# Gated keys made by TensorE in the first attention, cross attention by pairs of tiles, and copy and exponent swapped in the grouped attention

## Chip, cores and metric

One core of one Trainium2 chip runs the whole program. The metric is device time in microseconds (us) for one execution, the median of several runs; lower is better.

## What is computed

Two decoder layers over x (32 sequences of 64 positions, 256 wide), each with a first attention-like part, a cross attention to ctx (32 x 64 x 64) and a feed-forward part. Three of the six parts are touched. Cut to those, with 16 heads of 16:

```python
# part 0: first attention (h = rms_norm(layernorm(x)))
q, k, v = split(h @ w_qkv);  q, k = rope(rms_norm(q)), rope(rms_norm(k))
gamma = sigmoid(silu(h @ gg_w1) @ gg_w2)                 # one gate for each position
w     = softmax(where(causal, q k^T * scale, -inf))
q_mem = (w * 0.9**(i - j) * gamma[j]) @ k                # decay and gate on the keys
attn  = w @ v                                            # then out projection, memory, FFN
# part 1: cross attention, causal
qp = layernorm(x) @ Wq.T;  k, v = split(ctx @ Wkv_expand.T)
x  = x + (softmax(causal(qp k^T / 4)) @ v) @ Wout.T
# part 4: grouped attention, 32 query heads of 8 on 8 key heads
x  = x + softmax(q k^T / sqrt(8)) @ v                    # q = layernorm(x), k = v = ctx
```

## The kernel before

The 2048 positions are 16 tiles of 128 (two sequences each). x stays in SBUF (X) through all parts. Each part is a block of five instruction streams written by hand (TensorE "pe", ScalarE "act", VectorE "dve", GpSimdE "pool", SyncE "sp"). An engine runs its stream in the order in which the loop at the end of each stream calls its helpers, and waits on semaphores; no scheduler moves anything. The loops are software pipelines: in step k the calls belong to tiles k to k+4.

**First attention** (`layer0_attention`). A tile goes through these helpers. `make_qkv` (PE, L518) writes q and k to one PSUM bank and v to the other. `bring_qkv` (ACT, L646) copies q and k out (L652), squares them from PSUM (L653) and copies v to `v_raw` (L654); `place_v` (ACT, L656) spreads v_raw into `vk`, where each head has its values, its gated keys and a one side by side, by four copies (L662). `rotary` (DVE, L749) ends the norm and rotation of q and k (L761). `turn_k` and `turn_q` (PE, L535, L541) turn them, `bring_k` (ACT, L664) copies the turned keys to `kbd` (L671), `score` (PE, L548) makes the scores, `shift` (DVE, L780) takes the largest off, `exponent` (ACT, L680) follows, `turn` (PE, L566) and `bring_probT` (ACT, L684, the copy is L687) turn the probabilities, and `mix_values` (PE, L576) multiplies them with vk. `gate_keys` (DVE, L763) computes gamma times the decay for each position (L767, L769) and writes the gated keys into vk by four scalings (L776). `turn_h` (PE, L496) of a later tile needs the PSUM bank that kbd was copied from, so it waits for `bring_k`. `tile_stats` for tiles 4 to 15 stands in DVE's step k = -2.

**Cross attention** (`layer0_cross`). The same shape with one tile at a time: `turn_zc` (PE), `bring_zc` (ACT), `make_kv` (PE, keys L1314, values L1319), `make_q` (PE, L1330), `bring_k`, `bring_q`, `bring_v` (ACT, the last L1427), score to mix_values as above, `turn_out` (PE, L1374), `bring_out` (ACT), `project` (PE, L1380), `add` (DVE, L1509). Beside it the expert weights are read from HBM and split in a high and a low half: `scale_raw` (DVE, L1514), `split_high` (ACT, L1454), the low half on POOL (L1281). The block ends for all engines together; the experts start after it.

**Grouped attention** (`layer1_grouped`). 32 units, half a tile's heads each; scores are double-buffered. PE's step n is turn(n), every second step turn_z, score(n+2), mix_values(n) (L2324). ACT's step n is bring_probT(n) (L2362), every second step bring_q, exponent(n+2) (L2357). DVE's is norm_x (L2385) every second step, shift(n+2) (L2391, L2394), norm(n) (L2402, L2407).

## Time and profile before

| | us |
|---|---|
| median of 3 runs | 1474.27 (1473.75 to 1480.48) |
| the profiled execution | 1469.92 |
| its span, first to last instruction | 1468.1 |
| first attention, mix of tile 0 to mix of tile 13 | 146.0 |
| cross attention, mix of tile 0 to mix of tile 15 | 130.2 |
| grouped attention, mix of unit 0 to that of unit 31 | 145.7 |

Over the span PE is busy 81%, DVE 62%, ACT 39%, POOL 33%. These shares are means over stages with different limits, so each stage is read by itself: its period, what each engine waits for in one period, and TensorE's granted clock, which is 1.00 (2.4 GHz) or 0.5 (1.2 GHz) at any moment and a mean over a stretch. In the timeline, "[0.33 <-DVE x]" says that the engine was idle 0.33 us just before, until DVE's work on x.

### The profile page before, as it was taken

The numbers are of one execution on the slowest core, as the hardware profiler recorded it, in microseconds if no ns is written. First come the engines' busy times: TensorE is split into PE (matmuls) and PEld (weight loads), VectorE is DVE, ScalarE is ACT, GpSimd is POOL, SyncE is SP. The second block draws the span as 40 slices with busy tenths as digits, with TensorE's granted clock in tenths as the row PEclk, the third lists the DMA queues.
The fourth block names the chain that finished last, engine by engine and source line by source line (L and its number), as shares of the span: only waits on it lengthen the run. The fifth ranks groups of instructions, "written<-read, shape, count | busy, mean of one in ns | idle before, by whom it ended". The sixth has DMA issues, their size and how long they took to land. (4 is left out here: it accounts for less than half of the span.)

```text
span 1468.1 us, 28166 instructions
## 1 busy us (share of the span) xinstructions
PE 1196.2 (81%) x10822; PEld 783.6 (53%) x10822; DVE 908.4 (62%) x1771; ACT 576.7 (39%) x1046; POOL 483.7 (33%) x439
## 2 busy tenths in 40 slices
PE   3788876698897788868999999999789788875655
PEld 1556653464664566644666666666455466652323
DVE  3788864524423455536748668666478776666886
ACT  2465654534422466623333324322123444443222
POOL 4766642223322133212232332232266400012332
PEclk9899996899999799969999999999899888886777
DMA  8000000000000122243122211221000000000000
GB/s 245 15 2 2 2 2 0 1 1 0 1 1 1 33 67 67 67 164 106 62 66 70 68 63 65 71 71 58 0 1 0 1 2 2 2 2 1 15 15 29
DMA packets 53987, 52.88 MB, mean 36 GB/s; under 512 B 27550, under 2 KB 39656, under 8 KB 53864
## 3 DMA queue, kind: packets, MB, share of 16 engines
q1 hardware_dynamic: 52728, 51.17, 11.4%
q8 instruction: 82, 1.34, 0.4%
q14 instruction: 41, 0.34, 0.1%
q10 hardware_dynamic: 1136, 0.03, 0.0%
HBM read 48.82 MB, written 2.36 MB: 35 GB/s over the span
## 5 line engine op out<-in xcount | busy, mean ns | idle before, releaser
L1643 POOL TENSOR_TENSOR moe_h_low<-moe_hid,moe_h_high 128x512 f16<-128x512 f32 x96 | 112.0, 1167 | 285.8 <-ACT moe_h_high L1767 285.8
L1762 ACT ACTIVATE moe_sg<-moe_slot_ps 128x512 f32<-128x512 f32 x96 | 57.2, 596 | 230.9 <-PE moe_slot_ps L1669 223.6
L1839 DVE SCALAR_TENSOR_TENSOR moe_tmp<-moe_slot_ps,moe_sg 128x512 f32<-128x512 f32 x96 | 66.2, 689 | 83.4 <-PE moe_slot_ps L1669 81.2
L1669 PE MATMUL moe_slot_ps<-moe_z_high,w_high 128*128 128x512 f16 x384 | 115.6, 383 | 0.0
L1669 PE MATMUL moe_slot_ps<-moe_z_high,w_low 128*128 128x512 f16 x384 | 115.1, 382 | 0.0
L1669 PE MATMUL moe_slot_ps<-moe_z_low,w_high 128*128 128x512 f16 x384 | 114.8, 381 | 0.0
L1677 PE MATMUL moe_out_ps<-w_high,moe_h_high 128*128 128x256 f16 (+1 forms) x384 | 105.2, 274 | 7.0 <-POOL moe_h_low L1643 7.0
L1677 PE MATMUL moe_out_ps<-w_high,moe_h_low 128*128 128x256 f16 (+1 forms) x384 | 105.2, 274 | 0.0
L1677 PE MATMUL moe_out_ps<-w_low,moe_h_high 128*128 128x256 f16 (+1 forms) x384 | 105.2, 274 | 0.0
L344 POOL TENSOR_TENSOR rr<-rr,cst 128x32 f32<-128x32 f32 x16 | 87.3, 5459 | 2.3
L1843 DVE TENSOR_TENSOR moe_hid<-moe_tmp,moe_wide_w 128x512 f32<-128x512 f32 x96 | 69.7, 726 | 24.0 <-issue 15.3
L1767 ACT ACTIVATE moe_h_high<-moe_hid 128x512 f16<-128x512 f32 x96 | 59.9, 624 | 28.1 <-DVE moe_hid L1843 28.0
L2491 POOL TENSOR_TENSOR q_rel<-q_val,q_scale 128x1024 f32<-128x1024 f32 x20 | 38.3, 1917 | 93.5 <-DVE q_scale L2618 93.5
L2357 ACT ACTIVATE g_prob<-g_prob 128x1024 f32<-128x1024 f32 x32 | 33.8, 1057 | 81.0 <-DVE g_prob L2394 81.0
L1669 PEld LDWEIGHTS moe_slot_ps<-moe_z_high,w_low 128*128 128x128 f16 (+1 forms) x384 | 37.9, 99 | 46.2 <-issue 1.7
L2391 DVE TENSOR_REDUCE g_best<-g_score_ps 128x16 f32<-128x1024 f32 x32 | 39.0, 1219 | 37.9 <-PE g_score_ps L2307 37.9
L1669 PEld LDWEIGHTS moe_slot_ps<-moe_z_low,w_high 128*128 128x128 f16 (+1 forms) x384 | 37.8, 98 | 46.0 <-issue 1.1
L1281 POOL TENSOR_TENSOR w_low<-x_up_raw,w_high 128x1536 f16<-128x1536 f32 x8 | 24.9, 3108 | 109.1 <-ACT w_high L1454 109.1
L2324 PE MATMUL g_out_ps<-g_vk,g_probT 128*64 128x18 f32 x1024 | 36.9, 215 | 25.9 <-ACT g_probT L2362 25.9
L2276 POOL TENSOR_TENSOR X<-X,g_mix 128x256 f32<-128x256 f32 x16 | 11.6, 724 | 140.6 <-DVEq L2409 140.6
L2324 PEld LDWEIGHTS g_out_ps<-g_vk,g_probT 128*64 128x64 f32 x1024 | 33.7, 142 | 41.4 <-ACT g_probT L2362 35.7
L2525 PE MATMUL q_gu_ps<-q_wgu,q_zT 128*128 128x512 bf16 x128 | 45.0, 515 | 12.3 <-DVE q_val L2605 11.1
(347 smaller groups left out, 3072.2 us busy)
## 6 DMA issues: line engine op xcount, KB each, us to landing
moe_wide_w<-moe_shared_weights SPq DMA_DIRECT2D x64, 192.0 KB, 2.7
moe_wide_w<-moe_shared_weights SPq DMA_DIRECT2D x64, 128.0 KB, 2.9
moe_wide_w<-moe_shared_weights SPq DMA_DIRECT2D x64, 64.0 KB, 2.7
x_up_raw<-in_L_ffn_w_dram SPq DMA_DIRECT2D x16, 192.0 KB, 2.9
x_up_raw<-in_L_ffn_v_dram SPq DMA_DIRECT2D x16, 192.0 KB, 3.5
x_down_raw<-in_L_ffn_w_dram SPq DMA_DIRECT2D x8, 384.0 KB, 4.8
X<-in_x_dram SPq DMA_DIRECT2D x4, 512.0 KB, 4.8
mem<-in_L_attn_mem_w_dram SPq DMA_DIRECT2D x2, 1024.0 KB
```

The source lines that it names most:

```text
L344: return pool.tensor_tensor(out, out, half, ALU.pow)
L1643: pool.tensor_tensor(h_low[:, k % 2, :], hid[:, k % 2, :], h_high[:, k % 2, :], ALU.subtract).then_inc(lows, 1)
L1669: i = nc.tensor.matmul(slot_ps[:, b, x, :], ws[:, c, x, chunk_at(n)], zs[:, g % 2, c, :], start=k == 0, stop=k == 3 * C - 1)
L1677: i = nc.tensor.matmul(out_ps[:, j, :], hs[:, b, j * P:(j + 1) * P], ws[:, bass.ds(n, 1), :].rearrange("p a d -> p (a d)"), start=first an ...
L1762: act.activation(sg[:, k % 2, :], slot_ps[:, k % 2, 0, :], ACT.Silu, scale=1 / W_SCALE).then_inc(silu, 1)
L1767: act.activation(h_high[:, k % 2, :], hid[:, k % 2, :], ACT.Copy).then_inc(highs, 1)
L1839: dve.scalar_tensor_tensor(tmp[:, b, :], slot_ps[:, b, 1, :], H_SCALE / W_SCALE, sg[:, b, :], ALU.mult, ALU.mult).then_inc(taken, 1)
L1843: dve.tensor_tensor(hid[:, b, :], tmp[:, b, :], wide_w[:, k % R, :], ALU.mult).then_inc(hids, 1)
L2324: i = nc.tensor.matmul(out_ps[halves[b], hp * 2 * W:(hp + 1) * 2 * W], probT[:, n % 2, hp, halves[b]], vk[:, n // 2, hp % KP, b, :, :].rea ...
L2391: dve.tensor_reduce(best[:, n % 2, :], score, AX.X, ALU.max)
L2491: pool.tensor_tensor(blocks(rel[:, r, :]), blocks(val[:, r, :]), wide(scale[:, r, 1, :]), ALU.mult).then_inc(rels, 1)
L2525: i = nc.tensor.matmul(gu_ps[:, x, a:a + 512], zT[:, c, j * P:(j + 1) * P], wgu[:, x, c, a:a + 512], start=c == 0, stop=c == C - 1)
```

## The change

**First attention.** `make_qkv` makes v transposed by halves: eight small matmuls place each head's values in the partitions where vk wants them, so that `bring_qkv` copies v from PSUM right into vk (two copies, L676) and `place_v` and v_raw go. The square is taken from the copied q and k in SBUF, after a drain, and has a semaphore of its own. The gate becomes a matrix: a constant diagonal with half the decay (`eye_k`) is scaled by one DVE instruction (`scale_eye`), PE multiplies the turned keys with it (`gate_keys`, four matmuls at the end of PE's step, into unused columns of out_ps), and ACT copies the result into vk (`bring_gated`, two copies at the end of ACT's step). vk has three buffers. The statistics of tiles 4 to 15 move up a step on DVE.

**Cross attention.** Queries and keys are made for two tiles at once, with 128 columns in place of 64, in odd and even steps by turns; x is normed and turned five tiles ahead; `project` moves behind the next tile's `turn`, and `exponent` moves ahead in ACT's step. The split of the expert weights takes three pieces for each pair of tiles, with the scale inside ACT's copy, the low half on DVE in place of POOL, and two buffers.

**Grouped attention.** On ACT the copy of turned probabilities comes first and `exponent(n+1)` follows it; before, `exponent(n+1)` stood ahead of that copy. On PE score(n+2) moves ahead of turn_z.

The diff, cut:

```diff
                 def make_qkv(t):
-                    for a, n in ((0, 512), (512, 256)):
+                    for c in range(C):
+                        nc.tensor.matmul(score_ps[:, 0, :], hT[:, t % 2, c, :], wqkv[:, c, 0:2 * D], start=c == 0, stop=c == C - 1)
+                    for b in range(2):
                         for c in range(C):
-                            i = nc.tensor.matmul(score_ps[:, a // 512, 0:n], hT[:, t % 2, c, :], wqkv[:, c, a:a + n], start=c == 0, stop=c == C - 1)
+                            for par in range(2):
+                                heads = wqkv[:, c, 2 * D:3 * D].rearrange("p (h r d) -> p r h d", r=2, d=HD)[:, par, :, :]
+                                i = nc.tensor.matmul(score_ps[par * S:(par + 1) * S, 1, b * P:(b + 1) * P].rearrange("p (h d) -> p h d", d=HD),
+                                                     hT[:, t % 2, c, b * S:(b + 1) * S], heads, start=c == 0, stop=c == C - 1, skip_group_check=True)
...
+                def gate_keys(t):
+                    pe.wait_ge(eyes, t + 1)
+                    if t:
+                        pe.wait_ge(gated, t)
+                    if t >= 2:
+                        pe.wait_ge(mixes, t - 1)
+                    for b in range(2):
...
+                            i = nc.tensor.matmul(out_ps[par * S:(par + 1) * S, b, BW:BW + P].rearrange("p (h d) -> p h d", d=HD), gate_eye[half, t % 2, :],
+                                                 keys_of[:, par, :, :], start=True, stop=True, skip_group_check=True)
...
                     act.activation(qk[:, t % 2, :], score_ps[:, 0, :], ACT.Copy)
-                    act.activation(sq[:, t % 2, :], score_ps[:, 0, :], ACT.Square, scale=HD ** -0.5)
-                    act.activation(v_raw[:, t % 2, :], score_ps[:, 1, 0:D], ACT.Copy).then_inc(qkv_in, 1)
...
+                    for par in range(2):
+                        half = slice(par * S, (par + 1) * S)
+                        i = act.activation(vk[half, t % VR, :, :, par, 0:HD], score_ps[half, 1, 0:D].rearrange("p (b h d) -> p b h d", b=2, d=HD), ACT.Copy)
+                    i.then_inc(qkv_in, 1)
+                    act.drain()
+                    act.activation(sq[:, t % 2, :], qk[:, t % 2, :], ACT.Square, scale=HD ** -0.5).then_inc(squared, 1)
...
-                def gate_keys(t):
...
+                def scale_eye(t):
                     dve.wait_ge(gammas, t + 1)
...
+                    dve.scalar_tensor_tensor(gate_eye[:, t % 2, :], K["eye_k"], gam[:, t % 2, 0:1], K["eye_k"], ALU.mult, ALU.add).then_inc(eyes, 1)
...
                     if 0 <= k + 2 < NT:
+                        scale_eye(k + 2)
                         rotary(k + 2)
-                        gate_keys(k + 2)
...
-                    if k == -2:
+                    if k == -3:
                         for g in range(1, NG):
                             dve.wait_ge(loaded[g], 16)
                         tile_stats(dve, Xt, st, mv, range(TG, NT)).then_inc(stats, 1)
```

```diff
+        AHEAD, FIRST = 5, 4
...
+                                i = nc.tensor.matmul(qk_ps[half, q * P:(q + 1) * P], wqT[:, c, q * QW:(q + 1) * QW], zT[:, p % 2 * PT:(p % 2 + 1) * PT, c, half],
+                                                     start=c == 0, stop=c == C - 1, skip_group_check=True)
...
+                for k in range(-AHEAD, NT + 1):
+                    if 0 <= k < NT:
                         turn(k)
+                    if k >= 1:
+                        project(k - 1)
                     if 0 <= k + 1 < NT:
                         score(k + 1)
+                    if k % 2 and 0 <= (k + 3) // PT < NP:
+                        make_q((k + 3) // PT)
+                    if k % 2 == 0 and 0 <= (k + 2) // PT < NP:
+                        make_k((k + 2) // PT)
...
+                        act.activation(high, raw, ACT.Copy, scale=W_SCALE).then_inc(highs, 1)
...
+                        i = dve.scalar_tensor_tensor(low, raw, W_SCALE, high, ALU.mult, ALU.subtract)
...
                 exponent(0)
-                exponent(1)
                 for n in range(NU):
                     bring_probT(n)
+                    if n + 1 < NU:
+                        exponent(n + 1)
                     if n % 2 and n // 2 + 2 < NT:
                         bring_q(n // 2 + 2)
-                    if n + 2 < NU:
-                        exponent(n + 2)
```

How the order on the engines moves, at the three places on which the prediction rests:

ACT, one step of the first attention. Before:

```order
L634 ACTIVATE hT<-hk_ps 128x256
L687 ACTIVATE probT<-probT_ps 128x1024
L638 ACTIVATE gate_t<-gq_ps 64x128
L682 ACTIVATE prob<-prob 128x1024
L644 ACTIVATE gam<-gq_ps 128x1
L662 ACTIVATE vk<-v_raw 64x8x16 x4
L652 ACTIVATE qk<-score_ps 128x512
L653 ACTIVATE sq<-score_ps 128x512
L654 ACTIVATE v_raw<-score_ps 128x256
L691 ACTIVATE mixT<-probT_ps 128x512
L671 ACTIVATE kbd<-hk_ps,tab 128x4x64 x2
L678 ACTIVATE qT<-gq_ps 128x256
```

The same step in the changed kernel:

```order
L654 ACTIVATE hT<-hk_ps 128x256
L710 ACTIVATE probT<-probT_ps 128x1024
L658 ACTIVATE gate_t<-gq_ps 64x128
L705 ACTIVATE prob<-prob 128x1024
L664 ACTIVATE gam<-gq_ps 128x1
L673 ACTIVATE qk<-score_ps 128x512
L676 ACTIVATE vk<-score_ps 64x16x16 x2
L679 ACTIVATE sq<-qk 128x512
L714 ACTIVATE mixT<-probT_ps 128x512
L694 ACTIVATE kbd<-hk_ps,tab 128x4x64 x2
L701 ACTIVATE qT<-gq_ps 128x256
L685 ACTIVATE vk<-out_ps 64x16x16 x2
```

Four copies ahead of qk are gone; between qk and kbd one copy of v has become two, and two more stand behind qT.

PE, one step of the cross attention (an odd one, with the queries of a pair) in the changed kernel; in an even step L1338 `x_qk_ps<-x_cT,x_wkT 64x128 x8` stands in the place of L1329:

```order
L1372 MATMUL x_probT_ps<-tab,x_prob 128x128 x8
L1398 MATMUL x_turn_ps<-x_woutT,x_aoT 128x256 x2
L1355 MATMUL x_score_ps<-causal_b,ident_b 128x512 x2
L1363 MATMUL x_score_ps<-x_kbd,x_qT 64x128 x16
L1329 MATMUL x_qk_ps<-x_zT,x_wqT 64x128 x16
L1316 MATMUL x_turn_ps<-tab,x_z 128x128 x2
L1317 MATMUL x_turn_ps<-tab,ctx 64x128
L1381 MATMUL x_out_ps<-x_vk,x_probT 64x34 x16
L1348 MATMUL x_v_ps<-x_wvT,x_cT 64x128 x4
L1392 MATMUL x_turn_ps<-tab,x_mix 128x128 x2
```

Before, every step had 8 key matmuls and 16 query matmuls of 64 columns, and `project` (128x256 x2) was its last work, ahead of the next `turn`.

ACT in the grouped attention, from the first exponents on. Before:

```order
L2357 ACTIVATE g_prob<-g_prob 128x1024 [waits att_shifted] x2
L2362 ACTIVATE g_probT<-g_probT_ps 128x1024 [waits att_mixed,att_turned]
L2357 ACTIVATE g_prob<-g_prob 128x1024 [waits att_shifted]
L2362 ACTIVATE g_probT<-g_probT_ps 128x1024 [waits att_mixed,att_turned]
L2353 ACTIVATE g_qT<-g_turn_ps 128x256 [waits att_scores,g1_zturned]
```

Changed:

```order
L2381 ACTIVATE g_prob<-g_prob 128x1024 [waits att_shifted]
L2386 ACTIVATE g_probT<-g_probT_ps 128x1024 [waits att_mixed,att_turned]
L2381 ACTIVATE g_prob<-g_prob 128x1024 [waits att_shifted]
L2386 ACTIVATE g_probT<-g_probT_ps 128x1024 [waits att_mixed,att_turned]
L2381 ACTIVATE g_prob<-g_prob 128x1024 [waits att_shifted]
L2377 ACTIVATE g_qT<-g_turn_ps 128x256 [waits att_scores,g1_zturned]
```

Between two copies still stands one exponent, but of an earlier unit: the copy of unit n is followed by the exponent of n+1, where it was that of n+2.

## Rows read from the trace of the kernel before

**Rows 1.** Three stretches: us, busy PE, PEld, DVE, ACT, POOL (instructions), clock, DMA, GB/s.

```profile
57.79:203.81 146.02, 120.52 (x1644) 87.88 (x1646) 122.96 (x244) 88.97 (x207) 94.07 (x53) 1.00 0.01 2
501.78:631.97 130.19, 112.89 (x1990) 86.89 (x1989) 70.54 (x104) 84.10 (x158) 33.13 (x14) 0.99 0.24 66
1171.10:1316.80 145.70, 120.95 (x1957) 91.75 (x1958) 95.67 (x135) 64.55 (x75) 10.87 (x15) 0.87 0.01 2
```

**Rows 2.** Timeline of one tile of the first attention, all engines.

```profile
126.65 2.85 PE L524 MATMUL score_ps<-wqkv,hT 128*128 128x512 f32 x8
...
129.52 0.69 DVE L761 TENSOR_TENSOR turned_qk<-turned_qk,rr 128x512 f32<-128x512 f32 x1
129.53 0.60 ACT L652 ACTIVATE qk<-score_ps 128x512 f32<-128x512 f32 x1 [1.42 <-PE score_ps L524]
130.03 0.59 ACT L653 ACTIVATE sq<-score_ps 128x512 f32<-128x512 f32 x1
...
130.50 0.39 ACT L654 ACTIVATE v_raw<-score_ps 128x256 f32<-128x256 f32 x1
130.65 1.96 DVE L776 TENSOR_SCALAR vk<-turned_qk,gam 64x128 f32<-64x128 f32 x4
...
130.77 0.62 ACT L691 ACTIVATE mixT<-probT_ps 128x512 f32<-128x512 f32 x1
...
131.41 0.84 ACT L671 ACTIVATE kbd<-hk_ps,tab 128x256 f32<-128x256 f32 x2
...
132.40 0.41 PE L502 MATMUL hk_ps<-tab,h 128*128 128x128 f32 x2 [0.98 <-ACT kbd L671]
...
134.20 0.86 PEld L573 LDWEIGHTS probT_ps<-tab,prob 128*128 128x128 f32 x8 [0.17 <-issue]
...
134.34 1.22 DVE L783 TENSOR_REDUCE best<-score_ps 128x16 f32<-128x1024 f32 x1 [0.26 <-PE score_ps L562]
...
136.50 1.16 PE L584 MATMUL out_ps<-vk,probT 128*64 128x66 f32 x32 [0.62 <-ACT probT L687]
```

**Rows 3.** Timeline of the first attention's start: the statistics of tiles 4 to 15.

```profile
37.48 4.02 DVE L333 BATCH_NORM_STATS2 st<-X 128x6 f32<-128x256 f32 x12
```

**Rows 4.** Timeline of one tile of the cross attention.

```profile
537.17 0.54 PEld L1314 LDWEIGHTS x_vk_ps<-x_cT,x_wkT 64*64 64x64 f32 x16
...
537.63 0.42 PEld L1319 LDWEIGHTS x_vk_ps<-x_wvT,x_cT 64*64 64x64 f32 x8
...
539.07 0.44 PE L1374 MATMUL x_turn_ps<-tab,x_mix 128*128 128x128 f32 x2 [0.77 <-DVEq L1505]
539.44 1.01 PEld L1330 LDWEIGHTS x_q_ps<-x_zT,x_wqT 128*64 128x64 f32 x32 [0.17 <-issue]
...
539.83 0.78 ACT L1427 ACTIVATE x_vk<-x_vk_ps 64x256 f32<-64x256 f32 x2
...
540.63 1.06 ACT L1438 ACTIVATE x_prob<-x_prob 128x1024 f32<-128x1024 f32 x1
```

**Rows 5.** Timeline of the cross attention's start and of its end.

```profile
482.54 0.74 DVE L1485 TENSOR_SCALAR x_z<-X,x_mv,x_rstd 128x256 f32<-128x256 f32 x2 [5.23 <-POOL x_rstd L344]
...
491.08 1.23 DVE L1490 TENSOR_REDUCE x_best<-x_score_ps 128x16 f32<-128x1024 f32 x1 [2.11 <-PE x_score_ps L1345]
...
637.24 1.64 POOL L1281 TENSOR_TENSOR w_low<-x_down_raw,w_high 128x768 f16<-128x768 f32 x1
```

**Rows 6.** Busy time as in rows 1, two pairs of units of the grouped attention.

```profile
1226.91:1236.61 9.70, 8.14 (x128) 6.00 (x124) 6.50 (x10) 4.21 (x5) 0.72 (x1) 0.82 0.01 2
1236.61:1245.03 8.42, 6.91 (x132) 5.31 (x128) 6.51 (x10) 4.21 (x5) 0.72 (x1) 1.00 0.01 2
```

**Rows 7.** Timeline of one unit of the grouped attention.

```profile
1236.73 1.06 ACT L2357 ACTIVATE g_prob<-g_prob 128x1024 f32<-128x1024 f32 x1 [3.50 <-DVE g_prob L2394]
...
1237.69 1.01 ACT L2362 ACTIVATE g_probT<-g_probT_ps 128x1024 f32<-128x1024 f32 x1
...
1238.75 1.11 PE L2324 MATMUL g_out_ps<-g_vk,g_probT 128*64 128x18 f32 x32 [1.31 <-ACT g_probT L2362]
```

More of the change, by code:

```diff
@@ L614, in _ @@
                         turn_q(k + 2)
+                        gate_keys(k + 2)
             @block.scalar
@@ L713, in _ @@
                         bring_q(k + 2)
+                        bring_gated(k + 2)
             @block.vector
@@ L1274, in _ @@
                     pool.sem_clear(sem)
-                for n, some in enumerate((slice(0, PT), slice(PT, NT))):
+                for n, some in enumerate((slice(0, FIRST), slice(FIRST, NT))):
                     pool.wait_ge(stats, 2 + n + 1)
                     power(pool, rstd[:, some], mv[:, some, 1], cst[:, 1, some], cst[:, 0, some]).then_inc(rstds, 1)
-                for it in range(NP):
-                    pool.wait_ge(highs, it + 1)
-                    for raw, (high, low) in parts(it):
-                        pool.tensor_tensor(low, raw, high, ALU.subtract)
-                    pool.drain().then_inc(split, 1)
             @block.tensor
@@ L1457, in _ @@
                 act.wait_ge(framed, 2)
-                for k in range(-2, NT):
+                for k in range(-AHEAD, NT):
                     if k >= 0:
                         bring_probT(k)
-                    if k + 2 < NT:
-                        bring_zc(k + 2)
-                    if k >= 0 and k % PT == 1:
-                        split_high(k // PT)
-                    if k + 2 < NT:
-                        bring_k(k + 2)
+                    if k % 2 and 0 <= (k + 3) // PT < NP:
+                        bring_q((k + 3) // PT)
+                    if k % 2 == 0 and 0 <= (k + 2) // PT < NP:
+                        bring_k((k + 2) // PT)
+                    if k + AHEAD < NT:
+                        bring_zc(k + AHEAD)
+                    if 0 <= k + 1 < NT:
+                        exponent(k + 1)
+                    if 0 <= k + 2 < NT:
+                        bring_v(k + 2)
@@ L1509, in add, with split_low @@
                     dve.tensor_tensor(Xt[:, t, :], Xt[:, t, :], turn_ps[:, 0:D], ALU.add).then_inc(added, 1)
[L1511 to L1521 removed]
+                def split_low(k):
+                    for it, n in share(k):
+                        dve.wait_ge(highs, it * (C + 1) + n + 1)
+                        raw, (high, low) = parts(it, n)
+                        i = dve.scalar_tensor_tensor(low, raw, W_SCALE, high, ALU.mult, ALU.subtract)
+                        if n == C:
+                            i.then_inc(split, 1)
+                for k in range(-AHEAD, NT + 1):
+                    if k >= 1:
+                        add(k - 1)
+                    if k + AHEAD < NT:
+                        norm_x(k + AHEAD)
+                    if k + AHEAD == FIRST - 1:
+                        tile_stats(dve, Xt, st, mv, range(FIRST, NT)).then_inc(stats, 1)
                     if 0 <= k + 1 < NT:
                         shift(k + 1)
+                    if 0 <= k < NT:
+                        norm(k)
                     if k >= 0:
[L1525 to L1529 removed]
+                        split_low(k - 1)
                 dve.drain()
```

257 lines of the change are left out of this document (115 added, 142 removed).

## The prediction

> **What bounds the kernel now.** I read the windows of the three stages first, then one period of each in the timeline, asking which wait ends last.
>
> In the first attention a tile takes 11.23 us (146.02 over 13 tiles) [rows 1]. PE and DVE are both busy for some 83% of it, so the shares do not say which one sets the period; the waits do [rows 2]. DVE is done and waits 0.26 us for scores. PE waits 0.98 us at L502 for ACT's kbd, and 0.62 us at L584 for ACT's copy. ACT waits 1.42 us at L652 for PE's projection L524, and from 129.53 on has no gap until kbd starts at 131.41. The loop is thus PE (scores, turn, mix, projection), then ACT (qk, sq, v_raw, mixT, kbd), then PE. DVE's rotation ends at 130.21 and the turned keys need some 0.6 us more, so kbd could start about 0.5 us sooner if ACT were free.
>
> In the cross attention a tile takes 8.68 us (130.19 over 15), of which PE is busy 7.53 (112.89 over 15) [rows 1]: PE is nearly the bound, and the 1.15 us of idle time holds waits such as the 0.77 us for the mix at L1374 [rows 4].
>
> In the grouped attention a pair of units takes 8.42 us at full clock and 9.70 where the clock is 0.82 [rows 6]; over all 15.5 pairs it is 9.40 on average, at a mean clock of 0.87 [rows 1]. PE's busy time at full clock is 6.91 a pair, DVE's 6.51 and ACT's 4.21 [rows 6]: no engine fills the period. ACT waits 3.50 us for DVE ahead of an exponent, and behind it in ACT's queue stands the copy L2362, on which PE then waits 1.31 us at L2324 [rows 7].
>
> **First attention, +12 us.** Off DVE go the four scalings L776 (1.96 us) and two tiny ones; one small instruction comes. DVE only waits longer for scores: worth 0, as the loop does not pass there. `place_v` goes from ACT ahead of L652, where ACT waits 1.42 us anyway: 0. The new `gate_keys` of PE fills part of the 0.98 us at L502, and `bring_gated` on ACT comes after qT, ahead of the copy of probabilities, for which PE is late anyway: 0 each. If that cover went, they would cost some 0.4 and 0.8 us a tile.
>
> What is on the loop is ACT's stretch from L652 to L671, now 1.88 us. After the change it is qk 0.50 (start to start), two half copies 0.80, drain and square 0.05 + 0.47, mixT 0.64 (130.77 to 131.41): 2.46 us [rows 2], so +0.58. The 0.80 is from the same form in the cross attention, 539.83 to 540.63 [rows 4], where the two copies do not overlap. The Trainium skill (ScalarE: Activation LUTs, What ACT_TABLE_LOAD costs) says that back-to-back ACTIVATEs overlap by about 93 ns; by that the stretch would be 0.18 us shorter and the sum 2 us lower, and the row decides against it here. Squares come later by this, but DVE, which takes them, now idles.
>
> `make_qkv` trades two matmuls of 128x256 for eight of half width and 128 columns, 16 instructions. If the halves run side by side as in L1319, where eight issue in 0.42 us [rows 4], they take 0.84 us, against a third of 2.85, 0.95: no change. If one after the other, 2.85 us over 3072 columns is 0.93 ns a column, 0.12 us each, 1.9 us in all: +0.95. A change of shape costs 0.17 us where PE goes from score to turn (134.20) [rows 2], and two such are new. I take +0.1, near the side-by-side end, since L1319 has the same halves. So +0.68 a tile, 13 times: +9.
>
> At the start the statistics (4.02 us, and some 1 for the aggregation) [rows 3] now stand ahead of tile 1's gate product, so that its projection comes 5 us later; they leave the place ahead of the first shift, which gives most of it back. I take +3 (0 to +5). Bounds for this stage: +2 (ACT hides half) to +24 (halves one after the other: 1.63 x 13 + 3).
>
> **Cross attention, -14 us.** Keys and queries of a tile issue in 0.54 + 1.01 = 1.55 us now [rows 4]. For a pair there are 48 instructions of twice the columns; at L1319's 0.0525 us that is 2.52, 1.26 a tile: -0.29. One after the other (0.12 us) it is 2.88 a tile, +1.33. `project` moved behind `turn`, with its copy made long before, and the early exponent take PE's wait for exponents; the wait at L1374 stays for some 0.5 us, for only the values stand between mix and it. Period 7.53 - 0.29 + 0.5 = 7.74, 0.94 less, 15 times: -14. The last five steps have no new tile to turn: -3. ACT (84.10 over 15, 5.6 a tile) and DVE (4.7) have room for the split pieces: three ACT copies less two, three DVE subtractions of some 1.0 us for a pair less two scalings, about +0.8 us a tile on DVE. POOL's last low half ended at 638.88 and held the stage; it goes: -1.
>
> The start pays: the first maximum came 8.5 us after the first z (491.08 less 482.54) [rows 5], and now waits for statistics of twelve tiles and the norm of tile 4: +4 (+2 to +7). Sum -14, bounds -20 and +14 (halves one after the other: (7.53 + 1.33 + 0.5 - 8.68) x 15 + 4).
>
> **Grouped attention, -37 us.** With the copy first, it starts when PE's transposes end, and PE's mix finds it ready. The loop that is left, transposes, copy 1.01, exponent 1.06 and back, is about 3.3 us [rows 2, 7] (the transposes by the 0.86 of eight weight loads, and some 0.4 estimated for handing over), under the 3.5 that PE (6.91 a pair) and DVE (6.51 and some 0.5 of drains) need. So 7.0 a pair at full clock. With PE waiting hardly at all, I expect the full clock to stay, as in both other stages, 1.00 and 0.99 with PE busy 83% and 87% [rows 1]. 15.5 x 7.0 = 108.5 against 145.7: -37. If the clock dips as now, a pair goes from 9.40 to about 8.2 (DVE's half does not stretch): -19. Late next is DVE.
>
> **Sum.** +12 - 14 - 37 = -39. Against the profiled execution's 1469.92 that is 1431; the median of the runs stands 4.35 above it. I name 1433, between 1431 and 1435.
>
> **Rivals.**
> (1) *The clock goes on dipping in the grouped stage.* For it: the pattern at full clock has PE busy 6.91 of 8.42 and still dips, and mix is 32 short instructions [rows 6, 7]. Against it: the wait of 1.31 goes. 1433 + 18 = 1451. The Trainium skill (TensorE: Matmul & The Clock Gate, A second HAM failure mode: psum-queue depth-cycling) tells of a clock that swings because of small gaps between groups of matmuls; no run here shows it yet for gaps this short.
> (2) *DVE sets the first attention.* Then 1.96 for L776 and an estimated 0.15 net for the tiny ones, 2.1 us a tile, come off in place of +9: 1433 - 39 + 3 = 1397. Against it: DVE's 0.26 us wait.
> (3) *The half-width matmuls run one after the other.* +24 and +14 in place of +12 and -14: 1473, no change. Against it: L1319, eight in 0.42.
> (4) *Slower: the clock falls in the first attention.* Place: PE there, which now waits longer between groups (the tile grows by 0.68 while PE's work grows by some 0.5). PE is busy 9.27 us a tile (120.52 over 13) [rows 1], of which some 8 lie on the loop; at 1.2 GHz they double, +8 a tile, +104 if always. It decides where the lower level holds for over 38% of the stage (39/104); at 55%, +57: 1490. Against it: 1.00 throughout, with waits of 0.98 now.
> (5) *A part does not take effect*, such as a wait that blocks PE five tiles ahead in the cross attention: its -14 is lost, 1447; inside the range.
>
> **Chances.** Forecast with (5) 0.68, (1) 0.16, (2) 0.05, (3) 0.06, (4) 0.05. The range takes in the forecast's own bounds (attention +2 to +24, cross down to -20, hence 1417 to 1447) and (1): 1414 to 1460; about 0.18 is outside. A measurement of this kernel tells some 0.5% (7 us) from no change. Faster: forecast, (1), (2), 0.89, and I add 0.01 from the low side of (3); no change 0.05 from (3); slower 0.05.
>
> **What would show it.** First attention: a tile takes 11.8 to 12.0 us, ACT has no gap from qk to kbd and that stretch is near 2.46; DVE waits 1.5 us or more for scores. Wrong if the tile is under 11.2. Cross: 7.6 to 7.9 us a tile, no POOL work at the end; a start some 4 us longer. Grouped: 7.0 us a pair, clock 1.00, PE's wait at mix under 0.3; wrong if DVE still waits over 1 us a pair for scores, or the clock is under 0.95.

## The result and the profile after

The changed kernel takes 1429.47 us (median of 4 runs, 1427.36 to 1434.98) against 1474.39 (4 runs): the ratio is 0.9692, with a 95% interval of 0.9654 to 0.9730. The profiled execution took 1428.19, its span is 1426.2 at a mean clock of 0.921 (before 1469.92, 1468.1 and 0.91).

To see where 41.9 us of span went, I cut both traces at the first and the last maximum of scores (VectorE's reduction) of each attention:

| stretch | before | after | change | term of the sum |
|---|---|---|---|---|
| start to first maximum | 43.46 | 48.30 | +4.84 | +3 |
| first attention, 15 gaps | 169.93 | 179.01 | +9.08 | +9 |
| to the first maximum of the cross attention | 277.69 | 281.17 | +3.48 | +4 |
| cross attention, 15 gaps | 132.25 | 119.24 | -13.01 | -14 and -3 |
| to the first maximum of the grouped attention | 540.77 | 536.46 | -4.31 | -1 |
| grouped attention, 31 gaps | 142.90 | 106.42 | -36.48 | -37 |
| to the end | 161.10 | 155.60 | -5.50 | none |

The three stages as in [rows 1] (us, busy PE, PEld, DVE, ACT, POOL with instructions, granted clock, DMA, GB/s; mix of tile 0 to that of tile 13, 0 to 15, unit 0 to 31):

```profile
61.51:217.71 156.20, 126.29 (x1880) 89.14 (x1893) 96.33 (x179) 89.35 (x194) 93.34 (x53) 1.00 0.01 2
519.41:634.51 115.10, 105.60 (x1583) 83.45 (x1596) 75.86 (x106) 76.96 (x137) 0.00 (x0) 0.96 0.24 63
1170.07:1277.12 107.05, 103.45 (x1928) 80.42 (x1929) 95.71 (x135) 64.79 (x76) 10.88 (x15) 1.00 0.01 3
```

A tile of the first attention takes 156.20 / 13 = 12.02 us, one of the cross attention 115.10 / 15 = 7.67, a pair of grouped units 107.05 / 15.5 = 6.91 at a clock of 1.00. Before, it was 11.23, 8.68 and 9.40 at 0.87.

One tile of the first attention in the timeline (start, us, engine, line, names; in brackets the idle time just before), the counterpart of [rows 2]:

```profile
147.16 1.98 PE L524 MATMUL score_ps<-wqkv,hT 128*128 128x512 f32 x4
...
150.21 0.60 ACT L673 ACTIVATE qk<-score_ps 128x512 f32<-128x512 f32 x1 [2.78 <-PE score_ps L529]
...
150.71 0.78 ACT L676 ACTIVATE vk<-score_ps 64x256 f32<-64x256 f32 x2
...
151.56 0.63 ACT L679 ACTIVATE sq<-qk 128x512 f32<-128x512 f32 x1
...
152.22 0.60 ACT L714 ACTIVATE mixT<-probT_ps 128x512 f32<-128x512 f32 x1
...
152.71 0.83 ACT L694 ACTIVATE kbd<-hk_ps,tab 128x256 f32<-128x256 f32 x2
...
153.31 0.35 DVE L759 TENSOR_SCALAR h<-z,rstd 128x256 f32<-128x256 f32 x1
...
153.69 0.41 PE L503 MATMUL hk_ps<-tab,h 128*128 128x128 f32 x2 [1.28 <-DVE h L759]
...
155.63 1.22 DVE L794 TENSOR_REDUCE best<-score_ps 128x16 f32<-128x1024 f32 x1 [1.97 <-PE score_ps L582]
```

From qk (150.21) to kbd (152.71) ScalarE has no gap, and the stretch is 2.50 in place of 1.88. From the projection's start (147.16) to qk it is 3.05 in place of 2.88 (126.65 to 129.53). VectorE waits 1.97 us for scores where it waited 0.26. L503 (TensorE's turn of h) starts 0.15 us after kbd ends at 153.54. The row of L503 names VectorE's h as what ended TensorE's wait; an experiment below shows that this name misleads.

One tile of the cross attention, against [rows 4]:

```profile
566.85 1.05 ACT L1459 ACTIVATE x_prob<-x_prob 128x1024 f32<-128x1024 f32 x1
...
567.67 0.44 PE L1392 MATMUL x_turn_ps<-tab,x_mix 128*128 128x128 f32 x2 [0.32 <-DVEq L1527]
...
569.05 1.13 PE L1398 MATMUL x_turn_ps<-x_woutT,x_aoT 128*128 128x256 f32 x4
...
570.23 0.38 PE L1355 MATMUL x_score_ps<-causal_b,ident_b 128*128 128x512 bf16 x1
```

The exponent (566.85) is now done at 567.90, before the turn of the mix ends, and the output projection (569.05) stands behind the next tile's turn.

One unit of the grouped attention, against [rows 7]:

```profile
1245.44 1.02 ACT L2386 ACTIVATE g_probT<-g_probT_ps 128x1024 f32<-128x1024 f32 x1 [1.46 <-PE g_probT_ps L2340]
...
1246.36 1.05 ACT L2381 ACTIVATE g_prob<-g_prob 128x1024 f32<-128x1024 f32 x1
...
1246.52 1.11 PE L2348 MATMUL g_out_ps<-g_vk,g_probT 128*64 128x18 f32 x32
1246.84 1.21 DVE L2414 TENSOR_REDUCE g_best<-g_score_ps 128x16 f32<-128x1024 f32 x1
...
1248.69 1.02 ACT L2386 ACTIVATE g_probT<-g_probT_ps 128x1024 f32<-128x1024 f32 x1 [1.28 <-PE g_probT_ps L2340]
```

The copy L2386 comes first and the mix starts 0.06 us after it ends (1246.46 to 1246.52). The row of the mix no longer has the 1.31 us of waiting.

### The profile page after: what moved, and what is told of

Its sections match the earlier page's. It is cut to its first block and busy times, and to the rows that moved or that the text cites. A ratio compares the mean times of both kernels' runs of the same rounds, so it can differ in the third digit from the quotient of the medians.

```text
span 1426.2 us, 27861 instructions
## 1 busy us (share of the span) xinstructions
PE 1178.2 (83%) x10719; PEld 774.2 (54%) x10758; DVE 893.3 (63%) x1699; ACT 571.7 (40%) x1014; POOL 443.8 (31%) x423
## 5 line engine op out<-in xcount | busy, mean ns | idle before, releaser
L1150 DVE SCALAR_TENSOR_TENSOR f_hidden<-f_chunk_ps,f_sg 128x512 f32<-128x512 f32 x24 | 16.6, 691 | 57.3 <-ACT f_sg L1067 57.3
L2548 PE MATMUL q_gu_ps<-q_wgu,q_zT 128*128 128x512 bf16 x121 | 40.1, 487 | 14.1 <-DVE q_val L2628 12.3
L1693 PEld LDWEIGHTS moe_slot_ps<-moe_z_high,w_high 128*128 128x128 f16 (+1 forms) x384 | 37.9, 99 | 25.5 <-issue 0.6
L920 POOL TENSOR_TENSOR f_poly_low<-f_poly,f_poly_high 128x512 f16<-128x512 f32 x32 | 36.9, 1172 | 46.1 <-ACT f_poly_high L1046 46.0
L2386 ACT ACTIVATE g_probT<-g_probT_ps 128x1024 f32<-128x1024 f32 x32 | 32.8, 1024 | 43.4 <-PE g_probT_ps L2340 43.4
L1701 PEld LDWEIGHTS moe_out_ps<-w_high,moe_h_high 128*128 128x128 f16 x384 | 38.0, 99 | 21.3 <-issue 6.6
L472 POOL TENSOR_TENSOR rot<-qk,rope 128x256 f32<-128x256 f32 x32 | 23.1, 741 | 83.4 <-ACT vk L676 83.4
```

Of the source, the lines that this page charges most:

```text
L920: pool.tensor_tensor(poly_low[:, m, :], poly[:, m % 2, :], poly_high[:, m, :], ALU.subtract).then_inc(poly_lows, 1)
L1693: i = nc.tensor.matmul(slot_ps[:, b, x, :], ws[:, c, x, chunk_at(n)], zs[:, g % 2, c, :], start=k == 0, stop=k == 3 * C - 1)
L1701: i = nc.tensor.matmul(out_ps[:, j, :], hs[:, b, j * P:(j + 1) * P], ws[:, bass.ds(n, 1), :].rearrange("p a d -> p (a d)"), start=first an ...
L2386: act.activation(probT[:, n % 2, :, :], probT_ps[:, :, :].rearrange("p c (h q) -> p (c h) q", q=P), ACT.Copy).then_inc(probT_in, 1)
L2548: i = nc.tensor.matmul(gu_ps[:, x, a:a + 512], zT[:, c, j * P:(j + 1) * P], wgu[:, x, c, a:a + 512], start=c == 0, stop=c == C - 1)
```

## Experiments

The clock of a stretch differs between executions of one kernel by more than some of these effects (last section), so what an edit does in its own stage is read from the maxima in its trace, and the total stands beside it.

### The first attention put back

```diff
-layer0_attention of the change, and its constants
+layer0_attention of before, and its constants
```

> The changed kernel with the first attention of before put back; cross and grouped stages stay changed. Theory (the new first attention costs time: its tile rose from 11.24 to 12.03 us in the traces, the last maximum came 13.9 us later): 1429.5 - 14 = 1416, with 11.24 a tile. Rival (what the first attention loses is hidden or given back by the stages behind it): 1429, no change.

Measured 1424.80 (1420.22 to 1432.90), ratio to before 0.9627 (0.9575 to 0.9679). A tile takes 11.24 us again and the last maximum of the stage comes at 217.14, 10.2 us earlier than in the changed kernel. Of that the total shows only 4.7, and the two kernels' runs overlap: two of the four runs are at 1420, two at 1429 and 1433, and the profiled one is the slowest. In its trace every later stretch is longer than in the changed kernel's, though the code is the same: 4.8 us up to the cross attention, 1.0 in it, 2.8 up to the grouped attention, 4.0 in it and 2.5 behind it. In the grouped stage the second and third gap take 5.19 and 5.48 us at a clock of 0.52, where the changed kernel has 3.43 and 3.25 at 1.00. The cost in the stage is confirmed; the total alone would not have shown it. It is 10.2 and not the expected 13.9, as this run's first maximum comes at 47.01: the 43.46 of the kernel before was an early start of one execution.

### The square moved behind kbd

```diff
+                def square(t):
                     act.drain()
...
                     if 0 <= k + 2 < NT:
                         bring_k(k + 2)
                         bring_q(k + 2)
+                    if k + 3 < NT and k != -2:
+                        square(k + 3)
```

> The changed kernel with one move on ScalarE: the square of the first attention goes behind the copies of keys and queries. Theory A (the loop is ScalarE's stretch from qk to kbd alone): the stretch falls by 0.55, a tile 11.5, 1429.5 - 7 = 1422. Theory B (the sums of squares stand ahead of the next tile's norm in VectorE's queue, and TensorE's next turn of h waits for that norm, already as late as kbd): h comes 2.4 us later than kbd allows, the stretch saves 0.55, a tile 13.9, 1429.5 + 25 = 1454. I hold B.

Measured 1420.26 (1419.54 to 1420.79), ratio 0.9605 (0.9563 to 0.9647). I held theory B, and it fell; A is right. A tile takes 11.32 us. The timeline of one tile:

```profile
134.69 0.60 ACT L673 ACTIVATE qk<-score_ps 128x512 f32<-128x512 f32 x1 [2.66 <-PE score_ps L529]
...
135.98 0.60 ACT L716 ACTIVATE mixT<-probT_ps 128x512 f32<-128x512 f32 x1
...
136.48 0.83 ACT L696 ACTIVATE kbd<-hk_ps,tab 128x256 f32<-128x256 f32 x2
...
137.45 0.41 PE L503 MATMUL hk_ps<-tab,h 128*128 128x128 f32 x2 [0.56 <-ACT kbd L696]
...
139.41 0.35 DVE L766 TENSOR_SCALAR h<-z,rstd 128x256 f32<-128x256 f32 x1
```

The stretch from qk to kbd is 1.79 us, 0.71 shorter, and the tile is 0.71 shorter. B rested on the row of L503 in the changed kernel, which names h as what TensorE waits for. Here h is ready at 139.76, 2.3 us after L503 started: h has two buffers, and the one computed there belongs to the next tile. L503 starts 0.14 us after kbd ends, as it did in the changed kernel, where kbd and the next h merely ended 0.1 us apart. That VectorE's norm is off the loop is shown a second time by the next run.

```diff
-                    if k + 4 < NT:
+                    if k <= 0:
                         norm_x(k + 4)
...
+                    if 0 <= k and k + 5 < NT:
+                        norm_x(k + 5)
                     if 0 <= k + 3 < NT and k != -2:
                         squares(k + 3)
```

> As the run with the late square, and VectorE computes the next tile's norm ahead of the sums of squares. Theory (ScalarE's stretch from qk to kbd bounds the loop once h is out of the way): 1.94 us in place of 2.49, a tile 11.48, 13 times -0.55: 1422. Rival (the half-width projections or the gated keys on TensorE are what lengthened the tile): no change, 12.0 a tile, 1429.

Measured 1420.05 (1418.86 to 1425.03), ratio 0.9602 (0.9561 to 0.9644), a tile 11.32 us: the same as without this second move. The stretch on ScalarE is what counts, not the order on VectorE.

### All but qk and the values taken out of the stretch

On top of the two moves the mixed rows go behind the queries, and the scaled identity behind the rotation:

```diff
                     if k + 3 < NT:
                         bring_qkv(k + 3)
-                    if k >= 0:
-                        bring_mix(k)
                     if 0 <= k + 2 < NT:
                         bring_k(k + 2)
                         bring_q(k + 2)
+                    if k >= 0:
+                        bring_mix(k)
...
-                        scale_eye(k + 2)
                         rotary(k + 2)
+                        scale_eye(k + 2)
```

> The changed kernel with the first attention's order rearranged: on ScalarE qk, both copies of values, kbd, queries, then mixed rows and square; on VectorE the next tile's norm ahead of the sums of squares and the scaled identity behind the rotation. Theory (ScalarE's stretch is the loop, freed of all but qk and the value copies; the rotation on VectorE ends about as late): stretch 1.3 to 1.5, a tile 10.9 to 11.1, 13 times about -1: 1429.5 - 14 = 1415, with 1412 to 1418. Rival (TensorE or VectorE binds at about 12 whatever ScalarE's order): 1429.

Measured 1412.76 (1411.49 to 1415.31), ratio 0.9559 (0.9516 to 0.9602), below both the kernel before and the change. A tile takes 10.83 us. Its timeline:

```profile
134.23 0.60 ACT L673 ACTIVATE qk<-score_ps 128x512 f32<-128x512 f32 x1 [2.78 <-PE score_ps L529]
...
134.72 0.78 ACT L676 ACTIVATE vk<-score_ps 64x256 f32<-64x256 f32 x2
...
135.52 0.84 ACT L696 ACTIVATE kbd<-hk_ps,tab 128x256 f32<-128x256 f32 x2
...
136.51 0.41 PE L503 MATMUL hk_ps<-tab,h 128*128 128x128 f32 x2 [0.35 <-ACT kbd L696]
```

The stretch is 1.29 us, two copies of values and little else.

Is it then the gated keys that pay? The same rearrangement with the first attention of before, where VectorE gates the keys and the projection has full width:

```diff
+                def square(t):
+                    act.drain()
+                    act.activation(sq[:, t % 2, :], qk[:, t % 2, :], ACT.Square, scale=HD ** -0.5).then_inc(squared, 1)
...
-                    if k >= 0:
-                        bring_mix(k)
...
                     if 0 <= k + 2 < NT:
                         bring_k(k + 2)
                         bring_q(k + 2)
...
+                    if k >= 0:
+                        bring_mix(k)
+                    if k + 3 < NT and k != -2:
+                        square(k + 3)
```

> The first attention of before (VectorE gates the keys, ScalarE places the values later, full-width projection) with the same rearrangement as the run that was best so far: square from SBUF late, kbd and queries ahead of the mixed rows, the next norm ahead of the sums of squares; cross and grouped stages as changed. Theory (only the order on ScalarE between qk and kbd matters; gating keys on TensorE and the relief of VectorE bring nothing): a tile 10.65 to 10.85, as short as with gated keys on TensorE, 1408 to 1413. Rival (with ScalarE's stretch out of the way VectorE binds, as its four scalings of 2 us a tile are back): 11.2 us a tile or more, 1416 to 1424.

Measured 1413.90 (1410.11 to 1417.89), ratio 0.9552 (0.9519 to 0.9584); a tile takes 10.83 us, the same:

```profile
130.91 0.60 ACT L653 ACTIVATE qk<-score_ps 128x512 f32<-128x512 f32 x1 [1.43 <-PE score_ps L525]
...
132.02 2.03 DVE L784 TENSOR_SCALAR vk<-turned_qk,gam 64x128 f32<-64x128 f32 x4
...
132.37 0.84 ACT L675 ACTIVATE kbd<-hk_ps,tab 128x256 f32<-128x256 f32 x2 [0.59 <-PE hk_ps L532]
...
135.44 1.22 DVE L791 TENSOR_REDUCE best<-score_ps 128x16 f32<-128x1024 f32 x1
```

VectorE's scalings L784 are back for 2.03 us, and its maximum starts with no wait noted before it, so VectorE has become tight; but the period is no longer. Here kbd waits 0.59 us for the turned keys, where with gated keys on TensorE it stood behind the value copies. So in this stage moving the gate to TensorE brings nothing that the order alone does not.

The last run on this stage moves the statistics of tiles 4 to 15 behind tile 1's gate product:

```diff
                     if k == -2:
+                        for g in range(1, NG):
+                            dve.wait_ge(loaded[g], 16)
+                        tile_stats(dve, Xt, st, mv, range(TG, NT)).then_inc(stats, 1)
                         squares(1)
...
-                    if k == -3:
-                        for g in range(1, NG):
-                            dve.wait_ge(loaded[g], 16)
-                        tile_stats(dve, Xt, st, mv, range(TG, NT)).then_inc(stats, 1)
```

> The rearranged kernel (1412.8 in its own run), and the statistics of tiles 4 to 15 move on VectorE from ahead of tile 1's gate product to behind it, into 7 us in which VectorE waits for tile 1's square. Theory (the move of the statistics by the change costs at the start: TensorE waits 5.8 us for the gate product at L516): the first maximum comes 4 to 5 us earlier, 1408. Rival (the start is set by the projection and the norms behind it, the statistics are hidden): 0, 1413.

Measured 1414.74 (1409.77 to 1421.01), ratio 0.9561 (0.9514 to 0.9607). Inconclusive in time. In its trace tile 1's gate product starts at 29.09 where it was 33.29, and the first maximum at 46.44 where it was 49.04: 2.6 us, not 4 to 5. Between the two TensorE is slower in this execution: the granted clock is 0.61 against 0.64, tile 1's halved projection takes 1.98 in place of 1.09 us and its scores 1.96 in place of 1.25. The stretch from this stage to the cross attention, which no edit touches, then took 6.7 us more at a lower clock in the profiled execution (last section).

### Cross attention: the projection's place, and the pairs

```diff
                     if 0 <= k < NT:
                         turn(k)
-                    if k >= 1:
-                        project(k - 1)
...
                     if 0 <= k < NT:
                         turn_out(k)
+                        project(k)
```

> The changed kernel with the cross attention's output projection put back at the end of its own step, right behind the turn of the mix. Theory (TensorE then waits for ScalarE's copy, which stands behind two value copies: about 0.9 us a tile, and the exponents cover nothing): 15 x 0.9 = +14, 1443. Rival (pairing the tiles brings the gain, the place of the projection nothing): 1429 to 1432.

From first to last maximum the stage takes 133.12 us in place of 119.24: +13.9, the size that the theory had. A pair takes 17.09 in place of 15.41, 0.84 a tile; eleven such gaps make 9.2 of the 13.9, and the other 4.65 are the last three gaps, which take 9.92 to 9.97 each. One tile:

```profile
574.63 0.78 ACT L1453 ACTIVATE x_vk<-x_v_ps 64x256 f32<-64x256 f32 x2
575.44 0.38 ACT L1469 ACTIVATE x_aoT<-x_turn_ps 128x256 f32<-128x256 f32 x1
...
575.88 1.13 PE L1398 MATMUL x_turn_ps<-x_woutT,x_aoT 128*128 128x256 f32 x4 [0.94 <-ACT x_aoT L1469]
```

TensorE waits 0.94 us at the projection for a copy that stands behind the value copies on ScalarE. The total was 1455.86 (1445.50 to 1457.48), ratio 0.9832 (0.9769 to 0.9895). Only the fastest run, 1445.50, comes near the expected 1443; in the profiled one, the slowest, the stretch from the last maximum of the cross attention to the first of the grouped took 542.9 us in place of 536.5, and the grouped stage 110.35 in place of 106.42.

```diff
+                                for j in range(PT):
-                                i = nc.tensor.matmul(qk_ps[half, q * P:(q + 1) * P], wqT[:, c, q * QW:(q + 1) * QW], zT[:, p % 2 * PT:(p % 2 + 1) * PT, c, half],
+                                    i = nc.tensor.matmul(qk_ps[half, q * P + j * S:q * P + (j + 1) * S], wqT[:, c, q * QW:(q + 1) * QW], zT[:, p % 2 * PT + j, c, half],
                                                          start=c == 0, stop=c == C - 1, skip_group_check=True)
...
```

> The changed kernel with the query and key matmuls of a pair of tiles issued tile by tile again (96 in place of 48 for a pair, half the columns each), all else as changed. Theory (pairing saves only the issue of the matmuls, 0.29 us a tile in my sum): a tile 7.95 to 8.0 in place of 7.70, 14 x 0.27 = +4, 1433. Rival 1 (pairing carries most of the cross gain): a tile 8.4 or more, +10, 1440. Rival 2 (the saving is hidden behind waits): 0, 1429.

In this run the queries of the first tile of a pair carry only the second half of the sum over the model dimension, since the second tile's sum opens in the same bank between the two halves of the first; the instructions and their sizes are as said. Measured 1432.89 (1428.76 to 1435.34), ratio 0.9689 (0.9653 to 0.9726). A pair takes 15.66 us in place of 15.41, 0.12 a tile where I expected 0.27: between the theory and rival 2. That the total is the expected 1433 is chance: from first to last maximum the stage takes 119.46 us, only 0.22 more than in the changed kernel, as its last steps came out shorter. The matmuls of queries and keys by tile (ns min/median/max of one, first and last start, and one of the forms in which they come), for the change and for this run:

```profile
L1329 PE MATMUL x_qk_ps<-x_zT,x_wqT x256: 272/273/472, 500.3 to 604.1; 128*64 128x128 f32 x128
...
L1338 PE MATMUL x_qk_ps<-x_cT,x_wkT x128: 268/269/320, 504.7 to 610.6; 64*64 64x128 f32 x128
```

```profile
L1330 PE MATMUL x_qk_ps<-x_zT,x_wqT x512: 222/222/366, 502.1 to 607.7; 128*64 128x64 f32 x171
...
L1340 PE MATMUL x_qk_ps<-x_cT,x_wkT x256: 218/218/268, 506.5 to 614.3; 64*64 64x64 f32 x128
```

Twice as many instructions, each 222 in place of 273 ns, from which overlapping issue leaves 2.00 + 1.06 us a pair in the weight loads in place of 1.73 + 0.85: 0.48 us. Of that the period shows 0.25; the rest does not lengthen it. A later run has the halves of a tile's sum together and gives 15.62 (below), so the order of the halves has no part in it.

### Grouped attention: how much is the clock, how much the order

The grouped stage alone in the kernel before:

> The kernel before with the grouped stage of the change alone. Theory (the swap itself brings the 36 us from first to last maximum that the trace of the changed kernel shows, and 2.5 behind it): 1474.4 - 38 = 1436. Rival (part of it came from a clock or a start that the other two stages' changes left behind): -25 or less, 1449.

Measured 1435.75 (1431.53 to 1438.16), ratio 0.9725 (0.9673 to 0.9777), 106.42 us from first to last maximum, as in the changed kernel. The gain needs nothing of the other two stages.

Only the clock: more work for TensorE where it waits, in the kernel before.

```diff
+                    if n % 2 == 0:
+                        for c in range(8):
+                            nc.tensor.transpose(turn_ps[:, 256 + c % 2 * P:256 + (c % 2 + 1) * P], ident, ident)
                     mix_values(n)
```

> The kernel before with eight extra transposes of the identity ahead of every second mix in the grouped stage, into columns nobody reads: some 1 us of work where TensorE waits 1.3 us for the copy. Theory (the lower clock there comes with TensorE's waits: a pair is 8.42 at full clock against 9.22 on average from first to last maximum): clock 0.97 or more, a pair 8.4 to 8.6, 15.5 x -0.7 = -11: 1463. Rival (the waits are not what the clock follows, the swap gains by the loop alone): clock 0.87 as before, the extra work costs, 1474 to 1482.

Measured 1460.40 (1458.49 to 1465.37), ratio 0.9891 (0.9834 to 0.9947). The window from first to last maximum, and one wait of it:

```profile
1172.47:1300.55 128.08, 119.17 (x2008) 91.37 (x2000) 98.50 (x134) 63.87 (x75) 12.46 (x15) 0.99 0.01 2
```

```profile
1220.21 1.09 PE L2341 MATMUL g_turn_ps<-tab 128*128 128x128 f32 x8
...
1221.58 0.59 PE L2324 MATMUL g_out_ps<-g_vk,g_probT 128*64 128x18 f32 x14 [0.27 <-ACT g_probT L2365]
```

The transposes L2341 fill the wait at the mix, which falls from 1.31 [rows 7] to 0.27 us. The clock is 0.99, and all pairs take 8.42, which before only those at full clock did [rows 6]. So 16 times 1.09 us of added work made the stage 14.8 us shorter (142.90 to 128.08).

ScalarE's swap alone (TensorE's order as before), in the changed kernel:

```diff
-                    if n + 2 < NU:
-                        score(n + 2)
                     if n % 2 and n // 2 + 2 < NT:
                         turn_z(n // 2 + 2)
+                    if n + 2 < NU:
+                        score(n + 2)
```

> The changed kernel with TensorE's order in the grouped stage as before (turn of z ahead of scores), ScalarE's swap kept. Theory (the swap of copy and exponent on ScalarE carries the gain; TensorE's order shifts 0.68 us in every second unit, which the loop mostly absorbs): 0 to +5, 1429 to 1434. Rival (TensorE's order is what keeps the loop short): a pair near 8.4 again, 1429.5 + 23 = 1452.

```profile
1170.59:1279.52 108.93, 103.81 (x1888) 79.00 (x1880) 98.49 (x135) 64.15 (x75) 12.82 (x15) 0.99 0.01 2
```

From first to last maximum 108.93 us, 2.5 more than with both swaps and 34.0 less than before. The total, 1437.65 (1432.95 to 1438.95), ratio 0.9721 (0.9668 to 0.9775), is 8 us above the changed kernel's. The other 6 lie at the start in the profiled execution: the last maximum of the first attention comes at 233.74 in place of 227.31, where no edit was made.

TensorE's swap alone, together with queries and keys tile by tile (each tile's halves in sequence), both on the rearranged kernel:

```diff
...
+                exponent(1)
                 for n in range(NU):
                     bring_probT(n)
-                    if n + 1 < NU:
-                        exponent(n + 1)
                     if n % 2 and n // 2 + 2 < NT:
                         bring_q(n // 2 + 2)
+                    if n + 2 < NU:
+                        exponent(n + 2)
```

> The rearranged kernel (1412.8 in its own run) with two edits in two stages, read apart by the maxima of each stage. Cross attention: query and key matmuls tile by tile again, both halves of a tile's sum issued before the next tile's. Theory (half of the issue that pairing saves lies beside waits): 15.66 a pair as in the earlier run tile by tile, against 15.41, +2. Rival (the order of the halves decided that run): 15.9 or more, +4. Grouped attention: ScalarE's order of before (copy behind the exponent of two units on), TensorE's order of the change kept. Theory (ScalarE's order is what held the pair at 8.4): a pair of 7.7 to 8.4 where the clock is full, 120 to 140 from first to last maximum against 106.4. Rival (TensorE's swap carries as much): 110 or less. Sum by the theories: 1429 to 1449.

Measured 1436.39 (1435.35 to 1440.44), ratio 0.9710 (0.9647 to 0.9773). The grouped window:

```profile
1156.58:1276.98 120.40, 105.38 (x1888) 79.49 (x1880) 99.73 (x134) 63.00 (x74) 12.79 (x15) 0.98 0.01 2
```

120.40 us, at the low end of the 120 to 140 expected, a pair 7.81, at a clock of 0.98. So TensorE's swap alone takes 22.5 us off the 142.90, filling the wait without work off the loop 14.8, ScalarE's swap alone 34.0, and both swaps 36.5. These overlap: each of them ends the dips of the clock, which is worth 14.8 once, and the rest is the loop, up to 21.7.

## Why the prediction held, and which steps missed

The three terms come to +13.92 - 13.84 - 36.48 = -36.40 us, where the sum said -39. The -5.50 at the end, which the sum did not have, brings the change of the span to -41.9. So 5.5 us came from where the prediction expected nothing, and inside two of the stages misses cancel: that the number is only 3 us off is in part luck.

**Grouped attention.** -37 predicted, -36.48 measured between the maxima, and -38.65 from mix to mix as in [rows 1]. A pair takes 6.91 us (7.0), the clock is 1.00. VectorE's waits for scores fall from 37.2 to 1.6 us over the stage. The division also holds: of the -37, the sum had 15 from the clock (9.40 to 8.42 over 15.5 pairs) and 22 from the loop; the runs give 14.8 and 21.7. Rival 1, that the dips go on, is out. The Trainium skill (TensorE: Matmul & The Clock Gate, A second HAM failure mode: psum-queue depth-cycling) tells of a clock that swings when TensorE idles briefly between groups of matmuls; the trace agrees with it: with the wait at the mix filled, the clock rose from 0.87 to 0.99.

**First attention.** +12 predicted, +13.9 measured. Some 3 of the 13.9 belong to the early start of one execution: the other three executions with the old stage, and the start as before, have their last maximum at 216.5 to 217.1 and not at 213.39. A tile grew by 0.78 us, not 0.68. ScalarE's stretch is 2.50 (2.46 predicted), and taking pieces out of it shortens the tile by the same amount, 0.71 for 0.71. Inside the stretch two misses cancel: from the square to mixT it is 0.66 where the sum had 0.47, and from mixT to kbd 0.49 where it had 0.64. VectorE's relief is idle time, 1.97 us at the scores, and rival 2 is out. Two terms were small: the halved projection costs +0.17 a tile, not +0.1, and the start +4.84, not +3 (in other runs the first maximum came at 46.5 to 47.0 with the old stage and mostly at 49.0 to 50.8 with the new one, so some 3 is usual). The two copies of values show no overlap: 0.78 us for two of 0.39. The Trainium skill (ScalarE: Activation LUTs, What ACT_TABLE_LOAD costs) says that back-to-back ACTIVATEs overlap by about 93 ns; by an estimate from that figure the stretch would have been 0.18 us shorter. The trace agrees with the rule for the pair before, where vk starts 0.50 after the start of a 0.60 us copy, but not for these two.

**Cross attention.** -14 predicted, -13.84 measured (+3.48 - 13.01 - 4.31), and a tile takes 7.67 to 7.70 (7.74). But the sum came out by misses that cancel. The step "the last five steps have no new tile to turn: -3" failed. The last two gaps take 8.71 and 9.06 us, 17.77 together, against 17.66 before the change and 7.41 to 7.99 for the changed gaps ahead of them. TensorE's missing work turns into a longer wait for VectorE's mix, and the clock falls in these steps:

```profile
612.00:634.00 22.00, 17.01 (x187) 13.28 (x190) 12.59 (x18) 11.30 (x18) 0.00 (x0) 0.77 0.04 12
```

```profile
613.24 0.56 PE L1392 MATMUL x_turn_ps<-tab,x_mix 128*128 128x128 f32 x2 [0.69 <-DVEq L1527]
613.62 1.97 PE L1372 MATMUL x_probT_ps<-tab,x_prob 128*128 128x128 f32 x8
...
621.95 0.44 PE L1392 MATMUL x_turn_ps<-tab,x_mix 128*128 128x128 f32 x2 [1.72 <-DVEq L1527]
```

The wait at L1392 is 0.32 us in a full step. The clock is 0.77 in this window; over the last two gaps alone it is 0.81, and it was 1.00 there before the change. The eight transposes of a tile take 1.97 us in place of 1.09. Even at full clock little is saved: in the run with the first attention put back, the clock is 1.00 up to 618 us, and the two light gaps ahead of that take 7.42 us each, where full ones take 7.98 and 7.43 by turns; the last one takes 8.98.

On the other side the end gave -4.31 in place of -1: from the last maximum to the start of the experts it is 11.66 us in place of 15.95. The last exponent starts 2.55 us behind the maximum in place of 4.04, as it no longer stands behind the copy of the mix. And the split of the last weights, which before began with a wait for their DMA and ended on POOL at 638.88, is no longer the last work:

```profile
629.38 0.96 DVE L1514 TENSOR_SCALAR x_up_raw<-x_up_raw 128x1536 f32<-128x1536 f32 x1 [2.87 <-DMA x_down_raw<-in_L_ffn_w_dram]
```

Here too the size is in part that of one execution: the same stretch took 11.3 to 14.2 us in the other runs with the stage as changed or without pairs, and 14.6 to 16.1 in those with the old stage. The start is +3.72 when read within its own stage, from the first statistics to the first maximum (14.85 to 18.57), against +4. Pairing was priced right as issue (0.24 a tile by the weight loads, 0.29 predicted), yet only half of that is on the path; the projection's place, which I counted only as cover for exponents, is worth 0.84 a tile, that is nearly all of the stage's gain. Little of the gain is left for the exponent's place, the norms five tiles ahead and the split of the weights, which no run takes apart.

**Rivals 3 and 4** are out: the eight half-width matmuls of the projection take 1.09 us for 16 instructions (0.84 side by side, 1.9 one after the other), and the clock of the first attention stays at 1.00. Rival 5 is out as well: each of the three stages shows its own change. **The end**, -5.50, was not in the sum. 2.55 of it lie between the last grouped maximum and the first statistics of the quantised part (9.57 us in place of 12.12): TensorE is busy 5.39 us there in place of 6.62, at a clock of 0.94 in place of 0.75, which is 1.2, and the rest is shorter waiting. The run with the grouped stage alone has the same 9.58 us there. The other 2.95 lie in the quantised part, which the change does not touch; the whole end, counted from the last grouped maximum, took 155.6 to 161.3 us over these runs. What sets the time of the quantised part was not settled.

## What to carry to other kernels

When an engine's work between two others' is on the loop, count that stretch alone: moving work off an engine that waits (here VectorE's gating) gave nothing, and taking one square out of the stretch gave its whole length. A short wait of TensorE can cost time beyond its length: useless work put into 16 waits of some 1.3 us made the grouped stage 14.8 us shorter, at a clock of 0.99 in place of 0.87. So order such a wait away, or fill it, and do not expect lighter steps at a stage's end to be faster. A releaser in a timeline is an inference: before building on it, look whether the same name is a buffer of the next tile.

## What was not expected of the hardware

Work added to TensorE shortened the kernel: 17 us (16 x 1.09) of transposes whose result nobody reads, and the ratio is 0.9891 (0.9834 to 0.9947), a small gain but clear of 1.

Untouched code differs by as much as an edit. The stretch from the first attention's last maximum to the cross attention's first, in the rearranged kernel and in the same kernel with the statistics moved:

```profile
213.39:492.69 279.30, 223.08 (x1484) 142.68 (x1486) 111.11 (x170) 105.53 (x188) 75.83 (x75) 0.90 0.03 9
```

```profile
211.04:497.01 285.97, 229.57 (x1483) 144.99 (x1485) 111.11 (x169) 105.44 (x188) 75.51 (x75) 0.88 0.03 9
```

The same instructions take 279.30 us at a clock of 0.90 and 285.97 at 0.88: 6.67 us, with TensorE busy 229.57 us in place of 223.08 and nearly the same busy times of VectorE, ScalarE and GpSimdE. The totals of one kernel spread by up to 12.7 us in four runs, and those of the kernel before by up to 17.8 in seven (1471.55 to 1489.38). So an effect below some 10 us was to be read from the gaps of its own stage, which in the middle of the changed stages repeat to some 0.05 us from run to run.
